# Layer 1's feed-forward down products: seven of nine as three passes on rounded halves

**Profiler page.** One profiled execution on the slowest core, in us unless ns is written; L12 is line 12 of the kernel. 1 busy time (PEld: TensorE's weight loads), 2 busy tenths in 40 slices (PEclk: granted clock), 3 DMA queues, 4 the chain that ended last, 5 costly groups with the idle time before them and its releaser, 6 DMA issues.

```text
span 193.7 us, 3684 instructions; the slowest of 8 cores (190.8 to 193.7 us)
## 1 busy us (share of the span) xinstructions
PE 180.9 (93%) x1398; PEld 138.2 (71%) x1398; DVE 109.0 (56%) x347; ACT 97.9 (51%) x194; POOL 19.2 (10%) x51
## 2 busy tenths in 40 slices
PE   6899999999979999999999699999997989999994
PEld 2498999756444345989998299996663344499994
DVE  2743433687886347335246965558668653665554
ACT  3785667654244638957775542225533343842220
POOL 2102601400000000021000100000011240000000
PEclk9999999999995799999999999999999699999999
DMA  4899899400000000000000000000000000000000
GB/s 84 234 295 314 199 299 324 176 0 0 3 0 0 3 0 0 0 3 2 0 3 0 0 0 3 2 0 3 3 0 0 3 0 0 3 0 0 3 0 27
DMA packets 6161, 9.64 MB, mean 50 GB/s; under 512 B 880, under 2 KB 2560, under 8 KB 6144
## 3 DMA queue, kind: packets, MB, share of 16 engines
q1 hardware_dynamic: 6144, 9.41, 16.8%
HBM read 9.28 MB, written 0.13 MB: 49 GB/s over the span
## 4 chain that ended last, share of the span: by engine, by line
PE 73%; DVE 19%; issue 2%; ACT 2%; DMA 2%; DVEq 0%
PE ps L943 14%; PE ps L844 9%; PE ps L845 9%; PE ps L848 9%; PE ps L1010 7%; PE ps L857 7%; DVE mx L776 5%; PE ps L1182 4%; PE ps L1096 2%; DVE stats L512 2%; PE ps L1088 2%; DVE xn L528 2%; DMA x<-in_x 2%; DVE rs_t L523 1%; PE ps L1098 1%
## 5 line engine op out<-in xcount | busy, mean ns | idle before, releaser
L857 PE MATMUL ps<-idle 128*128 128x512 bf16 x146 | 40.1, 406 | 3.7 <-POOL ident L306 1.7
L844 PE MATMUL ps<-xh,wh 128*128 128x256 f32 x138 | 42.6, 310 | 0.6 <-DVE xh L570 0.6
L845 PE MATMUL ps<-xh,wl 128*128 128x256 f32 x138 | 38.4, 280 | 0.0
L848 PE MATMUL ps<-xl,wh 128*128 128x256 f32 x138 | 37.8, 279 | 0.0
L420 ACT ACTIVATE arena<-ps,cols 128x256 f32<-128x256 f32 x64 | 26.9, 471 | 14.1 <-PE ps L848 13.9
L943 PE MATMUL ps<-wd,arena 128*128 128x128 f32 x256 | 33.0, 274 | 0.0
L943 PEld LDWEIGHTS ps<-wd,arena 128*128 128x128 f32 x256 | 30.8, 191 | 0.0
L844 PEld LDWEIGHTS ps<-xh,wh 128*128 128x128 f32 x138 | 26.1, 189 | 2.2 <-DVE xh L570 2.0
L857 PEld LDWEIGHTS ps<-idle 128*128 128x128 bf16 x146 | 13.6, 102 | 17.9 <-issue 3.1
L845 PEld LDWEIGHTS ps<-xh,wl 128*128 128x128 f32 x138 | 26.1, 189 | 0.0
L848 PEld LDWEIGHTS ps<-xl,wh 128*128 128x128 f32 x138 | 25.7, 188 | 0.0
(11 more groups left out here) (122 smaller groups left out, 213.6 us busy)
## 6 DMA issues: line engine op xcount, KB each, us to landing
up_raw<-in_w SPq DMA_DIRECT2D x3, 768.0 KB, 11.4
wd<-in_w SPq DMA_DIRECT2D x8, 256.0 KB, 7.6
up_raw<-in_w SPq DMA_DIRECT2D x7, 256.0 KB, 7.6
wd<-in_w SPq DMA_DIRECT2D x3, 384.0 KB, 13.8
aw<-in_attention SPq DMA_DIRECT2D x1, 640.0 KB, 13.4
rows<-in_rows SPq DMA_DIRECT2D x1, 384.0 KB, 11.4
up_raw<-in_w SPq DMA_DIRECT2D x1, 320.0 KB, 4.4
rope<-in_rope SPq DMA_DIRECT2D x1, 256.0 KB, 13.3
```

Of the source, the lines that this page charges most:

```text
L844: pe.matmul(dst, whi, xh[:, :], start=True, stop=False)
L845: pe.matmul(dst, wlo, xh[:, :], start=False, stop=False)
L848: return pe.matmul(dst, whi, xl[:, :], start=False, stop=True)
L857: pe.matmul(ps[:, bank, :], idle[:, 0:P], idle[:, :], start=True, stop=True)
```

**Timings so far.**

- time, three runs: 196.0, 201.46, 201.08 us; median 201.08
- the profiled execution's own time: 195.8 us
- its span, slowest core (all: 190.8 to 193.7): 193.7 us
- PE (TensorE matmul) busy: 180.9 us, 93%
- DVE (VectorE) busy: 109.0 us, 56%
- ACT (ScalarE) busy: 97.9 us, 51%
- POOL (GpSimd) busy: 19.2 us, 10%
- chain that ended last: PE 73%, DVE 19%, issue 2%, ACT 2%, DMA 2%
- of that chain, line 1010 (the down product): 7%

**Reference program.**

```python
def swiglu(x, w1, w2, w3):
    h = x @ w1
    return h * jax.nn.sigmoid(h) * (x @ w2) @ w3      # the product with w3 is "down"

gate_out = x @ gate_w
top_v, top_i = jax.lax.top_k(gate_out, 2)
...
probs = jax.nn.softmax(masked, axis=-1)
w = jnp.where(chosen, probs, 0.0)
out = jax.vmap(one_expert, in_axes=(0, 0, 0, 2))(ew1, ew2, ew3, w).sum(0)
out = out + swiglu(x, sw1, sw2, sw3)
...
x = x + 0.5 * _L1_ffn_ref(_layernorm(x, axis=-1), ...)
x = x + _L1_attn_ref(_layernorm(x, axis=-1), ...)
x = x + 0.5 * _L1_ffn_ref(_layernorm(x, axis=-1), ...)
```

**Change tried.** The down products of steps 0 to 6 (the shared expert and six routed ones) take three fp32r matmuls where one float32 matmul stood: `hh` with `wdh1`, `hh` with `wdl1`, `hl` with `wdh1`. ScalarE rounds `h` to `hh` after VectorE has made it, GpSimd subtracts to get `hl`, and the product waits for `hl`. GpSimd makes `wdh1` and `wdl1` once, in the attention of layer 0, in three pieces. Steps 7 and 8 keep the float32 product.

```diff
@@ -84,6 +84,7 @@
 UP1 = 2 * H1
 LOADS = NE + STEPS1
 THIRDS = 3
+SPLIT1 = STEPS1 - 2
 RING = 3
 LAG0, LAG1 = 2, 2
 ROUTED0 = 4
@@ -105,7 +106,8 @@
     "f0": {"xn": T, "u": PAIRS0, "h": PAIRS0, "down": PAIRS0, "weighed": NE - 1, "var_out": T, "rstd_out": T, **ENTRY},
     "a": {"xn": T, "proj": 4, "qk": 2, "qkh": 2, "qkl": 2, "qs": 3, "ks": 2, "max": PAIRS, "a": PAIRS, "b": PAIRS, "exp": PAIRS,
           "max_split": GROUPS, "mT": GROUPS, "less_max": GROUPS, "pv": GROUPS, "oT": GROUPS - 1, "on": 2, "y": T, **ENTRY},
-    "f1": {"xn": T, "u1": STEPS1, "u2": STEPS1, "sg": STEPS1, "h": STEPS1, "down": STEPS1 + 1, "weighed": STEPS1 - 1, **ENTRY},
+    "f1": {"xn": T, "u1": STEPS1, "u2": STEPS1, "sg": STEPS1, "h": STEPS1, "down": STEPS1 + 1, "weighed": STEPS1 - 1,
+           "hh": SPLIT1, "hl": SPLIT1, **ENTRY},
 }
 
 
@@ -153,6 +155,7 @@
         wh1, wl1 = sb("wh1", [P, WU1], F32R), sb("wl1", [P, WU1], F32R)
         up_raw = sb("up_raw", [P, max(WU0, WU1)])
         wd0, wd1 = sb("wd0", [P, NE, H0]), sb("wd1", [P, STEPS1, H1])
+        wdh1, wdl1 = sb("wdh1", [P, SPLIT1, H1], F32R), sb("wdl1", [P, SPLIT1, H1], F32R)
         gate = sb("gate", [P, 2, NE])
         cols = sb("cols", [P, NCOLS])
         rows = sb("rows", [P, 6, P])
@@ -323,6 +326,12 @@
                 pool.tensor_tensor(xb[:, :, :], x[:, :, :], row[:, None, :].broadcast_to([P, T, P]),
                                    ALU.add).then_inc(signal(ph, "xb"), 1)
 
+            def low_of_h(ph):
+                for e in range(SPLIT1):
+                    pool.wait_ge(*done(ph, "hh", e + 1))
+                    r = e % RING
+                    pool.tensor_tensor(hl[:, r, :], h[:, r, :], hh[:, r, :], ALU.subtract).then_inc(signal(ph, "hl"), 1)
+
             rows_of = ident[:, :].rearrange("p (h d) -> p h d", d=HD)
 
             def place(m, r):
@@ -344,6 +353,11 @@
             half_variance("f0a", "out")
             half_variance("a0", "in")
             stream_plus("a0", rows[:, R_O, :])
+            for i in range(-(-SPLIT1 // THIRDS)):
+                es = slice(i * THIRDS, min((i + 1) * THIRDS, SPLIT1))
+                pool.wait_ge(sem(f"down1_in{i}"), 16)
+                link(pool.tensor_copy(wdh1[:, es, :], wd1[:, es, :]))
+                pool.tensor_tensor(wdl1[:, es, :], wd1[:, es, :], wdh1[:, es, :], ALU.subtract).then_inc(sem("down1_split"), 1)
             half_variance("f0b", "in")
             stream_plus("f0b", hbeta)
 
@@ -354,6 +368,7 @@
             pool.tensor_copy(identb[:, :], ident[:, :]).then_inc(sem("masks"), 1)
             half_variance("f0b", "out")
             half_variance("f1a", "in")
+            low_of_h("f1a")
             half_variance("a1", "in")
             stream_plus("a1", rows[:, R_O1, :])
             for n in range(PAIRS - 2):
@@ -362,6 +377,7 @@
                 pool.affine_select(out=p, in_=p, compare_op=ALU.is_ge, fill=0.0, base=0,
                                    pattern=[[0, 2], [0, 2], [1, P]], channel_multiplier=-1).then_inc(sem("a1.clear"), 1)
             half_variance("f1b", "in")
+            low_of_h("f1b")
 
 
         @block.scalar
@@ -441,6 +457,11 @@
                     act.activation(sg[:, e % 2, :], ps[:, e % 2, :], ACT.Silu).then_inc(signal(ph, "sg"), 1)
                     if e == 0:
                         tanh_of(ph)
+                    if e < SPLIT1:
+                        act.wait_ge(*done(ph, "h", e + 1))
+                        if e >= RING:
+                            act.wait_ge(*done(ph, "down", e - RING + 1))
+                        act.activation(hh[:, e % RING, :], h[:, e % RING, :], ACT.Copy).then_inc(signal(ph, "hh"), 1)
 
             def attention(ph, layer):
                 stage_starts(ph, ACT.Exp)
@@ -997,18 +1018,26 @@
                 def down(e):
                     if e >= len(Y1):
                         pe.wait_ge(*done(ph, "weighed", e - len(Y1) + 1))
-                    if first and e % THIRDS == 0:
-                        pe.wait_ge(sem(f"down1_in{e // THIRDS}"), 16)
-                    pe.wait_ge(*done(ph, "h", e + 1))
+                    if first and e < SPLIT1 and e % THIRDS == 0:
+                        pe.wait_ge(sem("down1_split"), e // THIRDS + 1)
+                    if first and e == SPLIT1:
+                        pe.wait_ge(sem(f"down1_in{STEPS1 // THIRDS - 1}"), 16)
+                    pe.wait_ge(*done(ph, "hl" if e < SPLIT1 else "h", e + 1))
                     for c in range(C1):
                         for t in range(T):
                             ins = down_product(e, c, t)
                     ins.then_inc(signal(ph, "down"), 1)
 
                 def down_product(e, c, t):
-                    start = c == 0 and (t == 0 or e == STEPS1 - 1)
-                    return pe.matmul(ps[:, y1_bank(e, t), tokens_of(t)], h[:, e % RING, tokens_of(t, c * SEQ)], wd1[:, e, c * P:(c + 1) * P],
-                                     start=start, stop=c == C1 - 1, skip_group_check=True)
+                    dst, of = ps[:, y1_bank(e, t), tokens_of(t)], tokens_of(t, c * SEQ)
+                    start, stop = c == 0 and (t == 0 or e == STEPS1 - 1), c == C1 - 1
+                    w = slice(c * P, (c + 1) * P)
+                    if e >= SPLIT1:
+                        return pe.matmul(dst, h[:, e % RING, of], wd1[:, e, w], start=start, stop=stop, skip_group_check=True)
+                    high = hh[:, e % RING, of]
+                    pe.matmul(dst, high, wdh1[:, e, w], start=start, stop=False, skip_group_check=True)
+                    pe.matmul(dst, high, wdl1[:, e, w], start=False, stop=False, skip_group_check=True)
+                    return pe.matmul(dst, hl[:, e % RING, of], wdh1[:, e, w], start=False, stop=stop, skip_group_check=True)
 
                 def last_down():
```

**Outcome.** The edit cost 5.1% of the run time.

The changed kernel takes 205.45 us (median; 205.2 to 207.49 over 10 runs); the kernel before took 196.34 us beside it. The ratio is 1.0508, 95% interval [1.0449, 1.0567]: about 5% or 9 to 10 us slower. The profiled core spans 203.1 us where it was 193.7.

A forecast was written before the change was run, and what follows sets the result against it. TensorE was taken to bound layer 1's feed-forwards; 3 to 6 us for longer blocks plus 2.2 us for later starts, summed as 5 to 8, likeliest 6.5, on 195.8 to 196.0 gave about 202.5; predicted 203 us, range 199 to 208.

The forecast's parts named there:

- TensorE bounds the stage, so the block is paid in full: Layer 1's feed-forwards: TensorE's instructions follow without a gap, so a longer down product costs its full extra, 0.21 to 0.44 us.
- The load, not the moving columns, paces the new matmuls: Split down products: halving the passes gives little below 0.11 us each, because the load of 128 x 128 stationary values stays.
- Each new matmul at 0.092 to 0.11 us: Twelve instructions per split down product: 1.10 to 1.33 us a block, 3 to 6 us more for 14 blocks.
- Down(0) starts 1.1 us later in each stage: Start of each layer 1 feed-forward: ScalarE's rounding and GpSimd's subtraction come before down(0); 2.2 us for two stages.
- Later steps have enough lag: Steps after the first: the rounding and subtraction fit into the two steps of lag, about 1.7 us to spare.
- The split of the weights costs little in the attention: Weights split while GpSimd is idle in the attention: little cost, perhaps some contention with VectorE; no size given.
- the other median before, 201.08 us: Whole kernel: as the median before was 201.08, the time may also come out near 207 us.
- The rival, moving columns at 0.06 us: New matmuls paced by moving columns: block 0.72 us, about 196 us total; chances: faster by over 2% 0.04, within 2% 0.16.

**Why the direction was right and the sum too small.**

The cause of the loss: in layer 1's feed-forwards TensorE works without a gap once the first block is under way, and three fp32r passes need twelve loads of 128 stationary columns where the float32 product needed eight. With those loads 0.112 us apart each of the 14 split blocks grew by 0.45 us, 6.3 us of the 9.5 us that a core at full clock lost. With the float32 product put back behind all of the new rounding and waiting, the kernel took 198.7 us, against 205.45 with the three passes and 196.2 before.

**TensorE bounds the stage, so the block is paid in full: right.** A step went from 2.30 to 2.75 us.

**The load, not the moving columns, paces the new matmuls: right.** With 64 instead of 128 moving columns the starts stayed 0.11 us apart and the stage at full clock took 29.50 us against 29.51. With 64 instead of 128 stationary columns they came 0.06 us apart and the stage took 25.51 us. The Trainium skill, "TensorE: Matmul & The Clock Gate", section "LDWEIGHTS (loading the stationary operand)", gives a load P / 1.2 ns for P columns; worked out from that, an estimate, 128 columns take 107 ns and 64 take 53. The traces have 112, 5% more, and about 60, and the second may as well be the pace of the 128 moving columns. The same page, section "Back-to-back issue gap", gives about 81 ns between matmuls of 128 moving columns; for these operands of four bytes the trace has 112, and the measurement decides.

**Each new matmul at 0.092 to 0.11 us: the lower bound was misread, and the term came out too small.** The prediction took its lower bound from the gate product, four float32 instructions with eight moving columns: 0.37 us from its first start to the next product's, divided by four. The starts one by one, before the change (start us, duration us; a row that says x2 holds an instruction and the one behind it, and its start is the former's):

```profile
170.63 0.17 PE L878 MATMUL ps<-gate,xT 128*128 128x8 f32 x1
170.66 0.37 PE L878 MATMUL ps<-gate,xT 128*128 128x8 f32 x2
170.78 0.37 PE L878 MATMUL ps<-gate,xT 128*128 128x8 f32 x2
170.89 0.26 PE L878 MATMUL ps<-gate,xT 128*128 128x8 f32 x1
171.00 0.37 PE L844 MATMUL ps<-xh,wh 128*128 128x256 f32 x1
```

Only the first distance is short, 0.03 us, behind a product of 256 moving columns; the other three are 0.11 us, with eight moving columns. The first distance of a split block, behind the same product, is short too (183.48 to 183.54, 0.06 us). So 0.092 us was the mean of one short distance and three whole ones, and the kernel before already showed the load's 0.112 us, which the new matmuls kept at 128 moving columns and at 64. A block grew by 0.45 us and not by 0.21 to 0.44, and the term is 6.3 us instead of 3 to 6.

**Down(0) starts 1.1 us later in each stage: right in kind, a little small.** TensorE idled 1.05 us in the second stage and 1.13 us in the first for GpSimd's subtraction, and by the starts down(0) came 1.21 us late. The rounding took 0.63 us and the subtraction 1.27 us, and from the end of `h` to the first down matmul 2.08 us passed, so 0.18 us went into the hand-overs. With the float32 product in all nine steps, but the rounding, the subtraction and the waits kept, the first stage was 1.36 us longer than before and the second 1.3. Without GpSimd's subtraction the wait was gone and the stage 1.34 us shorter. Two stages cost 2.6 us where 2.2 were forecast.

**Later steps have enough lag: right.** After down(0) no down product waited, and the steps were 2.75 us apart with GpSimd at work or without it.

**The split of the weights costs little in the attention: named as a possibility, left out of the sum.** It costs 0.57 us. GpSimd's cast of 768 columns and VectorE's cast of eight columns of maxima ran at the same time and ended together, 0.83 us for what takes VectorE 0.18 alone, and TensorE waits for those maxima. With the split left out both came back: 0.18 us and 32.68 us for the attention (32.64 before, 33.21 after). The Trainium skill, "GPSIMD Engine Reference", section "1. Specifications", has the two engines share SBUF interfaces, with contention for VectorE's instructions in a two-port mode or with two SBUF inputs. The 0.83 us fits that: the cast has one input, so of the two conditions it would be the first. That the cast ran in such a mode no run here shows.

**Sum.** 6.3 + 2.6 + 0.57 = 9.5 us, as between cores at full clock; between the medians (205.45 and 196.34) it is 9.1 us. The prediction's sum was 5 to 8 us, likeliest 6.5, and its 202.5 us 3 us short. That 205.45 us still lies inside the stated 199 to 208 is in part luck: the sum alone ends at 204 us, and the part above it allowed for the other median before, 201.08 us, which fell to 196.34 with more runs.

**The rival, moving columns at 0.06 us, fell** by the run with 64 moving columns.

**What to carry to other kernels.**

Price a TensorE block whose matmuls have few moving columns by the stationary loads in it, not by passes or streamed columns: here each load of 128 four-byte columns took 0.112 us whether 64 or 128 columns followed, and with 256 columns it was 0.117. A float32 product of this shape has two loads and three fp32r passes have three, so the split lost. With the two passes that share a stationary operand made into one matmul of 256 moving columns the block was back at 0.88 us, which is no less than the float32 block's 0.89, and adding up the low half was left out of that; a gain from splitting isn't shown here in either form. Read a pace from single starts: the mean over a short group hides a first distance that is shorter than the rest.

A chain through GpSimd that fits into the pipeline's lag still shows once per stage, at its start (1.3 us here), and a GpSimd cast can hold a small one of VectorE's for its whole length (0.83 us for 0.18, for one of the four casts of maxima in layer 0's attention).

**What the hardware showed besides.**

- The distance of two starts was 0.06 us with 64 stationary and 128 moving columns, 0.11 with 128 and 64, 0.112 with 128 and 128, and about 0.117 with 128 and 256 (the up products).
- A VectorE instruction of eight columns took 0.83 us beside a GpSimd cast, 0.65 us more than alone.
- The granted clock dips for a few microseconds in a stage, and not on all cores: layer 1's attention took 31.6 us with the clock at 1.00 and 32.83 us at a mean of 0.95 on another core, layer 1's first feed-forward 29.5 and 31.1 us. In the profiled execution before, six of eight cores dipped in layer 1's attention; after, one of eight, but three in the feed-forward ahead of it. The metric is the slowest core's time, so a stage is best compared between cores at full clock. What brings a dip about isn't settled here.
